# Attention-times-values of a head in eight runs of two quads instead of seven of two or three

## The edit

Heads 0 to 14 take their values in seven runs of two quads at steps 12, 20, ... 60, and two quads at step 3 of the next head as before; there were six runs before that tail, two of them of three quads. The denominators' sums come at step 28 of the next head instead of 30, in both cases right behind a run of values. `DEN_UNIT` follows from `DEN_AT` and goes from 36 to 34, and with it the bank of the sums from the first of the four first-pass banks to the third. The tables of the last head stay.

```diff
-BURSTS = {12: (0, 1), 21: (2, 3), 30: (4, 5, 6), 40: (7, 8), 49: (9, 10), 58: (11, 12, 13)}
+BURSTS = {12: (0, 1), 20: (2, 3), 28: (4, 5), 36: (6, 7), 44: (8, 9), 52: (10, 11), 60: (12, 13)}
 TAIL_AT, TAIL = 3, (14, 15)
-DEN_AT = 30
+DEN_AT = 28
 LAST_BURSTS = {13: (0, 1), 21: (2, 3), 29: (4, 5), 37: (6, 7), 45: (8, 9), 53: (10, 11), 61: (12, 13)}
```

## The computation

```python
def reference(x, ctx_1024, ...):          # x: 1 x 512 x 512, ctx: 1 x 8192 x 512, all float32
    x = x + cross_attention(layernorm(x), ctx_1024, ctx_1024)
    x = x + linear_attention(layernorm(x))     # 16 heads, elu+1 features, causal scan
    x = x + top2_of_8_experts(layernorm(x))
    return x

def cross_attention(query, key, value):        # 16 heads of 32, the part that is changed
    q, k, v = query @ Wq + bq, key @ Wk + bk, value @ Wv + bv      # split in heads
    scores = einsum('bhqd,bhkd->bhqk', q, k) / sqrt(32)            # 512 x 8192 for each head
    attn = softmax(scores, axis=-1)
    return einsum('bhqk,bhkd->bhqd', attn, v) ... @ Wo + bo
```

## Where the time went without the edit

| what | value |
|---|---|
| time, median of 3 runs | 1375.28 us (1374.86 to 1379.35) |
| profiled execution: its own time, and its span | 1379.66 us, 1377.8 us |
| granted TensorE clock, share of full speed | 0.989 |
| busy: TensorE matmul, VectorE, ScalarE, GpSimd | 1352.5, 872.4, 702.4, 821.6 us |
| TensorE's named waits between 500 and 1150 us, in all | 1.3 us |
| start of the first values of head 0 and of head 15 | 407.9 us, 1125.1 us |
| folds into `dma_sum` (78): issue to landing, median (least, most) | 9.6 us (6.9, 13.3) |

### One profiled run, no edit

One profiled execution on the slowest core, in us unless ns is written; L12 is line 12 of the kernel. 1 busy time (PEld: TensorE's weight loads), 2 busy tenths in 40 slices (PEclk: granted clock), 3 DMA queues, 4 the chain that ended last, 5 costly groups with the idle time before them and its releaser, 6 DMA issues.

```text
span 1377.8 us, 19834 instructions
## 1 busy us (share of the span) xinstructions
PE 1352.5 (98%) x7388; PEld 901.5 (65%) x7388; DVE 872.4 (63%) x1361; ACT 702.4 (51%) x1276; POOL 821.6 (60%) x304
## 2 busy tenths in 40 slices
PE   9999999999989999999999999999999998989999
PEld 7778888888865555555555555555555544678787
DVE  5333433334368888878788887878888721568562
ACT  4222222223236767667676766667676775342420
POOL 4000000000009999999999999999999996362361
PEclk9999999999999999999999999999999999899999
DMA  6596666666747988988898898889889776430130
GB/s 235 160 293 191 209 194 206 196 204 198 233 145 177 221 198 198 210 191 199 195 221 201 191 218 189 198 196 217 202 193 215 154 171 155 150 122 2 35 119 30
DMA packets 114012, 248.99 MB, mean 181 GB/s; under 512 B 18558, under 2 KB 51626, under 8 KB 98571
## 3 DMA queue, kind: packets, MB, share of 16 engines
q1 hardware_dynamic: 102699, 166.12, 40.3%
q0 software_dynamic: 11232, 81.79, 29.3%
HBM read 103.64 MB, written 55.73 MB: 116 GB/s over the span
## 4 chain that ended last, share of the span: by engine, by line
PE 63%; DVE 3%; DMA 2%; ACT 2%; issue 1%; POOL 0%; SPq 0%; DVEq 0%; POOLq 0%
PE bank L773 18%; PE bank L786 16%; PE bank L758 16%; PE bank L1350 7%; DMA pool_sum<-inverses 1%; PE bank L853 1%; PE bank L813 1%; PE bank L809 1%; DVE o_part L1539 1%; ACT prob L1009 1%; PE bank L1217 1%; DVE rec L1562 0%; ACT keys L1385 0%; PE bank L1287 0%; DMA w_raw<-in_aWo 0%
## 5 line engine op out<-in xcount | busy, mean ns | idle before, releaser
L973 POOL TENSOR_TENSOR pool_sum<-prob,pool_sum 128x2048 f32<-128x2048 f32 x141 | 673.5, 4777 | 71.4 <-PE bank L786 62.2
L903 DVE TENSOR_REDUCE parts<-bank 128x1 f32<-128x512 f32 x952 | 580.7, 681 | 132.9 <-PE bank L758 131.3
L1009 ACT ACTIVATE prob<-bank 128x512 f32<-128x512 f32 x896 | 455.1, 613 | 151.5 <-PE bank L773 150.0
L773 PE MATMUL bank<-qs,keys 97*128 97x512 f32 x1024 | 415.2, 412 | 3.9 <-PEq L88 2.4
L758 PE MATMUL bank<-keys,qs 96*128 96x512 f32 x952 | 379.2, 398 | 0.0
L773 PEld LDWEIGHTS bank<-qs,keys 97*128 97x128 f32 x1024 | 193.1, 189 | 155.1 <-issue 92.0
L786 PE MATMUL bank<-prob,vh 128*32 128x512 f32 x1792 | 213.6, 600 | 0.0
L758 PEld LDWEIGHTS bank<-keys,qs 96*128 96x128 f32 x952 | 181.6, 191 | 38.6 <-issue 4.9
L246 POOL TENSOR_TENSOR o_part<-o_part 128x512 fp32r<-128x512 f32 x4 | 5.0, 1287 | 323.7 <-ACT bo_high L307 323.7
L266 ACT ACTIVATE khi<-bank,bk_sb 128x512 fp32r<-128x512 f32 x64 | 43.8, 690 | 213.3 <-PE bank L421 211.6
L336 DVE SCALAR_TENSOR_TENSOR klo<-bank,bk_sb,khi 128x512 fp32r<-128x512 f32 x64 | 47.7, 750 | 116.6 <-ACT khi L266 116.6
(11 more groups left out here) (209 smaller groups left out, 1293.1 us busy)
## 6 DMA issues: line engine op xcount, KB each, us to landing
dma_sum<-prob POOLq DMA_DIRECT2D x78, 1024.0 KB, 9.6
keys<-keys_high SPq DMA_DIRECT2D x112, 256.0 KB, 4.8
keys_high<-khi SPq DMA_DIRECT2D x16, 1024.0 KB, 4.4
keys_low<-klo SPq DMA_DIRECT2D x16, 1024.0 KB, 7.9
values<-o_part SPq DMA_DIRECT2D x16, 1024.0 KB, 8.8
vh<-values SPq DMA_DIRECT2D x32, 512.0 KB, 7.6
o_part<-in_ctxT SPq DMA_DIRECT2D x15, 1024.0 KB, 10.7
keys<-keys_low SPq DMA_DIRECT2D x56, 256.0 KB, 4.6
```

The costliest lines, as they stand in the source:

```text
L773: pe.matmul(score_bank(h, k)[:, :], keys[0:KM, u, k * P:(k + 1) * P], qs[0:KM, h % 3, :], start=True, stop=True).then_inc(score_ready, 1)
L903: dve.tensor_reduce(parts[:, n % C, n // C:n // C + 1], pass1[n % UNIT_BANKS][:, :], AX.X, ALU.max).then_inc(part_done, 1)
L973: pool.tensor_tensor(total, four(h, q), total, ALU.add).then_inc(pool_added, 1)
L1009: act.activation(one(h, k), score_bank(h, k)[:, :], ACT.Exp, scale=1.0 / math.sqrt(HD)).then_inc(exp_done, 1)
```

## Measured

The edit cost 1.0% of the run time.

The changed kernel took 1389.12 us (median of 5 runs, 1388.29 to 1395.75) against 1375.28 us: a ratio of 1.0103, 95% interval 1.008 to 1.0125, so 11 to 17 us slower where 5.9 were forecast. Run a second time beside other runs of the kernel before it came to 1.0123 (1.0105 to 1.0141).

What follows compares the result with a forecast made beforehand. The prediction took TensorE to bound the kernel, busy 1352.5 of 1377.8 us. It summed 1375.3 + 5.1 (added runs) + 1 (waits for folds) = 1381.4 us and predicted 1381.2 us, range 1377.5 to 1385.0.

Steps and rivals of the forecast that it cites:

- one more run of values in each of 15 heads: Heads 0 to 14 on TensorE: one run more each, 15 x 0.34 = 5.1 us, all on the path that sets the end.
- a price of its own, 0.34 us: TensorE's runs of values: entering and leaving a run, however long, costs about 0.34 us, besides 0.86 us a quad.
- GpSimd and VectorE have slack and gain a little: The engines beside TensorE: both were said to have slack and gain a little; no time was put on it.
- whether even spacing could take stalls away: Intervals within a head: known costs make some 47.9 us, leaving no stall that even spacing could remove.
- The sums at step 28 instead of 30: Denominators' sums, about 1.8 us sooner: a few heads will wait for the last fold, 1 us in all.

## Review

### Why the kernel became slower by more than twice the forecast

The kernel does, head by head, 64 steps of one score matmul and one matmul of a first pass over a later head; between them stand the runs of values, the matmuls of exponentials with the values. A quad is four steps' exponentials. The change made the heads 16.9 us longer in the profiled executions (734.0 against 717.1 us), mainly by three costs: one more run of values in each of 15 heads, 5.1 us; a wait of TensorE for VectorE in 14 heads, 3.6 us; and the start of the last head, 7.1 us. The prediction, 1381.2 us in a range of 1377.5 to 1385.0, had the first of them and the direction, and missed the other two; the time was 1389.1 us.

- **Every run of values has a price of its own, 0.34 us.** The prediction took it from runs of two and of three quads in the trace before (its rows give 0.33), and it held: a run of a single quad, tried in a kernel with nine runs, left 0.34 us again, and regular heads (those that wait for no transfer) went from 48.47 to 48.84 us. The Trainium skill, TensorEngine Tiling (Array Packing), Key Properties, says that changing the tiling mode drains TensorE. The values use 32 columns of the array where the scores use 128, so a price for each run, whatever its length, agrees with that; no run here takes a drain apart from the rest of the 0.34 us.
- **The step that failed first: "GpSimd and VectorE have slack and gain a little".** VectorE takes the maxima of the first pass. On the mean of a head it has slack, but in plain steps it has none: it takes 0.61 us for a maximum (4.88 us for eight) where a step of TensorE lasts 0.47, and it catches up only while TensorE does values. At step 55 the first pass of one head ends, and VectorE turns to the next with one reduction more. The kernel before had a run of three quads at step 58, beside that turn; the changed table has runs at 52 and 60, and the first-pass matmul of step 60 stands ahead of its run, so the stretch of steps there became 0.26 us longer, TensorE waiting for VectorE. Putting that run back to step 58, with eight runs kept, brought a regular head from 48.47 to 48.21 us; putting the last run of the kernel before from 58 to 60, with seven runs kept, made its regular head 0.67 us longer and its time 0.3% longer (1.0013 to 1.0049). The prediction asked only whether even spacing could take stalls away, found that there were none to take, and did not ask whether it could bring one.
- **What the sum left out: the last head's row of maxima.** The first score of a head waits for a row of maxima that SyncE sends when the head's first pass is done, in four pieces of 0.5 KB. At the last head there is no further first pass to fill the time. In the changed kernel GpSimd issued a fold, a transfer of 1 MB that adds exponentials to the denominators, 1.5 us behind the first piece, where the kernel before had 3.6 us between them. The fourth piece landed in 7.0 instead of 2.0 us, and TensorE stood for 5.45 us, and for 5.37 in a second trace of the same kernel. With three quarters of that one fold left out the piece took 3.3 us and the wait was 1.83, so the fold is what held it: the piece's small packets moved one turn at a time between the fold's packets of 8 KB. The Trainium skill, DMA: Bandwidth & Descriptors, Queues, rings and completion order, says that a transfer's signal of completion lands only after every earlier write of that DMA engine, across its queues. The order of the signals in the trace agrees with it, the fold's at 1134.0 to 1134.2 us and the piece's at 1134.2 to 1134.5, but that rule is not what made the piece late: its own packets were still moving until 1133.8 us. The rest of the 7.1 us came behind the wait, where the granted clock of TensorE was 0.50 (1.2 GHz) and a run of two quads took 3.23 us instead of 1.92.
- **Why the fold met the row.** Measured from the first values of that head, the row went out at 34.9 us in the kernel before and at 35.6 in the changed one, which has six runs with twelve quads ahead of step 55 where there were five with eleven; the fold, which GpSimd issues behind seven additions, went out at 38.5 and at 37.1 us. In the kernel before GpSimd had first waited 1.1 us for an older fold to land and began its additions 3.2 us behind those values, in the changed kernel 2.1. What set GpSimd's lag no run took apart.
- **How much of this is in the time is open.** With the shorter fold the part behind the start of the last head took longer, and the whole time did not fall measurably (ratio to the kernel before 1.0093, 1.0057 to 1.0129, against 1.0103, 1.008 to 1.0125). With the last run back at step 58, which took away the wait for VectorE and, in its trace, the late piece, all heads took 724.2 us instead of 734.0, and the ratio was 1.0066 (1.0043 to 1.009).
- **The sums at step 28 instead of 30 cost at most about what the prediction put on them, 1 us.** In the two traces of the changed kernel the stretches with the sums are longer by 0.3 and 1.1 us over all heads. With the sums at 28 but seven runs, one of them at 58, the heads took 717.6 us against 717.1, and two heads waited for their last fold, 1.3 us together. That kernel had ratio 1.0022 (1.0005 to 1.004). It removes the added runs, the held-up row and most of the wait for VectorE at once, and with them nearly all of the loss.

### What to carry to other kernels

Here every run of work in another shape of the array cost TensorE the same 0.34 us, whether it had 8, 16 or 24 matmuls, so join runs; but a run is also a rest for the engines that lag in between, and it belongs where one of them has something extra to do. Before a table of steps is evened out, look for the step at which another engine has its one irregular piece of work, and see what stood beside it. And a tiny transfer on the critical path can be nearly as late as a large one that is issued before its last piece: here 7.0 us instead of 2.0.

### What the runs showed that was not expected

- At the step into the last head, four transfers of 0.5 KB landed in 1.9 to 2.0 us by themselves, but one in 6.7 to 7.0 us where a transfer of 1 MB was issued beside it, and in 3.3 us where that moved a quarter; they were issued by different engines, SyncE and GpSimd.
- Where TensorE had stood for 5.45 us (1.83 with the shorter fold), its granted clock fell to 0.50 around the end of the wait; in the four traces where it stood for 0.27 us at most it was 1.00 there.
- The untouched part behind the first values of the last head took 245.7 to 253.4 us in eight traces, as much spread as the effects that were looked for. Most of that spread goes with the clock: the time in that part at a granted clock of 0.50 was 10.6 us where it took 245.7, and 24.2 and 24.1 us where it took 252.8 and 253.4; less half of that time, 238.9 to 241.3 us are left in all eight.
